# Attention layer on eight cores: query and key terms spread by on-chip DMAs over rows with a step of 8, query rows brought by the turn product

## The chip, the cores and the metric

The kernel runs on all 8 cores of one Trainium2 chip, in two dies of four cores. The cores do not exchange data. Each core computes 256 query rows of one of the two batch entries, against all 1024 keys of that entry. The metric is the device time of the slowest core in microseconds; lower is better.

A core has five instruction queues that run side by side and meet only at semaphores: the tensor engine (PE; PEld are its weight loads), the vector engine (DVE), ScalarE (ACT), GpSimd (POOL) and SyncE (SP), which here only issues DMAs. Each queue runs its instructions in order. A DMA that is issued on SP, ACT or POOL is then carried out by the core's 16 DMA engines.

## What is computed

One layer on x of shape (2, 1024, 128): a layer norm, then causal attention with 16 heads of width 8, then a small dense product quantised to fp8, and the sum with x.

```python
x = L0_attn_x
xn = _layernorm(x, axis=-1)
# attention, 16 heads of 8
Q, K, V = heads(xn @ WQ), heads(xn @ WK), heads(xn @ WV)
score = jnp.einsum('bhqd,bhkd->bhqk', Q, K) / jnp.sqrt(D_K) + mask
score = jnp.exp(score - jnp.max(score, axis=-1, keepdims=True))
score = score / jnp.sum(score, axis=-1, keepdims=True)
out = jnp.einsum('bhqk,bhkd->bhqd', score, V)
x = x + out.transpose(0, 2, 1, 3).reshape(B, S, E) @ WO + fp8_dense(xn)
```

## The kernel before

**Terms.** Queries and keys are fp32. So that the score products can run in bf16, ScalarE and POOL cut each into three bf16 parts (`parts`, high, middle, low; `cut_part` on ScalarE at L496, `take_rest` and `take_low` on POOL at L437 and L441). Of the nine products of parts, six are kept: the `TERMS`. One score product then contracts, for each head, 6 terms x 8 dimensions = 48 rows, and three more rows in which the negative row maximum (again as three bf16 parts) meets ones. For this the parts have to be copied to the right partitions of two tiles: `kr`, the keys, in two chunks n of 512 keys each, and `qz`, the queries.

**How the terms get there.** All copies are DMAs. A part of the queries is stored to the HBM tensor `q_terms` once for each of its terms (`store_queries`, SP); when all three stores have landed, two loads of 48 rows bring it to `qz` (L377, SP). The high and middle parts of the keys are stored to the HBM tensor `k_parts` (`store_keys`, on SP for chunk 0, on ScalarE for chunk 1), then loaded with the source repeated 3 or 2 times (`load_keys`, two loads of 24 or 16 rows for each part and chunk, SP). The low part goes straight from `parts` to `kr` (`load_low_keys`, two DMAs of 8 rows a chunk, issued by POOL at L340). The first score products of a chunk wait in `wait_rows(n)` for all key rows of the chunk and all query rows.

**Stages.** After the norm, the transposes and the projections, the heads are taken in four groups g of four heads. Each group has two passes:

- `A`: 9 banks of PSUM with raw scores (`max_scores`, L771 for groups 1 to 3, plus the causal mask as one more product at L775); the vector engine reduces each bank to row maxima (L620, L617). Group 0's maxima come from an fp32 product of `qk` and `q_first` (L765), which needs no terms.
- The maxima are joined and cut (`join_max`, `take_max_rest`, `take_max_low`, vector engine). `turn_max` (L787) transposes them on the tensor engine: 16 products of 64 columns with the 3 parts as weights. Two copies per group (`write_max`, L546 on ScalarE, L350 on the vector engine for a half of group 3) put the 3 rows of each half into `qz`.
- Then 5 `scores` steps (L820, mask at L826), each followed by the exponential on ScalarE (L535), and 5 `values` steps (L839).

`PLAN` fixes one order of these operations for the tensor engine. It begins with the nine banks of group 0 and the products for V, then `A 1 0`, `turn 0`, `A 1 1` to `A 1 4`, `scores 0`, `A 1 5` and so on; `A 1 0` waits for chunk 0 of the keys and `A 1 5` for chunk 1. Banks of `A`, turns, the dense product and the transposes of the outputs share a ring of three PSUM banks, so the tensor engine runs at most that far ahead of the vector engine. In the products of `A` all 128 rows of the array hold weights (`qz[:, h, ...]` is zero in the other half), and four products fill four blocks of 32 columns.

POOL quantises the dense product's operands (L407 to L431) after its key loads; the dense product (L850) waits for that.

## Time and profile before

| what | us |
|---|---|
| median of 3 runs | 90.19 |
| lowest and highest run | 88.94, 90.22 |
| span of the profiled execution, slowest core (core 3) | 87.0 |
| spans of the eight cores | 83.9 to 87.0 |
| tensor engine busy (774 products) | 58.4 |
| vector engine busy | 40.2 |
| ScalarE busy | 35.0 |
| POOL busy | 31.9 |

The span runs from the first to the last instruction of one core, so the time of a run is a little longer than it. All times are in microseconds from the start of the span. A line of the timeline gives the start, the duration, the engine (SPq, ACTq and POOL with DMA_DIRECT2D are DMA issues), the line of the kernel, what is written and read with its shape, how many instructions are merged into it, and in brackets how long the engine idled before it and what ended that. Products on the tensor engine overlap, so the distance from one start to the next says more than a duration.

### The profile page before, as it was taken

The page shows a single profiled execution, that of the slowest core. Times are in us where ns is not written, and L with a number is a line of the kernel's source. Part 1 is how long each engine was busy: PE and PEld are TensorE (multiplying, and loading weights), DVE is VectorE, ACT ScalarE, POOL GpSimd, SP SyncE. Part 2 cuts the span into 40 slices and gives each one's busy share as a digit, 9 for nine tenths or more (in the row PEclk, how much of TensorE's full clock was granted, in tenths as well). Part 3 has the DMA queues.
Part 4 walks back from the last instruction along what each step waited for, and adds up shares of the span by engine and source line. Part 5 has one row for each costly group of instructions (what it writes and reads, how often), then busy time and mean ns, then how long its engine had stood idle before and what let it go on. Part 6 is the DMA issues. An engine that isn't in the chain of part 4 may idle for free.

```text
span 87.0 us, 2211 instructions; the slowest of 8 cores (83.9 to 87.0 us)
## 1 busy us (share of the span) xinstructions
PE 58.4 (67%) x774; PEld 30.4 (35%) x774; DVE 40.2 (46%) x122; ACT 35.0 (40%) x53; POOL 31.9 (37%) x50
## 2 busy tenths in 40 slices
PE   2990588899994000038600499999999999899360
PEld 1320244344783000022100144354555565565140
DVE  2673956448763000009600068497698767003220
ACT  0331198582005000005130031475867589898120
POOL 5930733489770037779878720000000003000000
PEclk9999975999999995555555555599999999999965
DMA  0681500444453211111111000000000000000001
GB/s 0 182 194 47 121 0 1 138 134 104 132 132 114 83 77 79 79 56 60 53 53 45 4 0 0 8 0 0 8 0 0 8 0 8 4 8 0 0 0 60
DMA packets 4778, 4.33 MB, mean 50 GB/s; under 512 B 992, under 2 KB 4448, under 8 KB 4608
## 3 DMA queue, kind: packets, MB, share of 16 engines
q1 hardware_dynamic: 3184, 3.02, 11.1%
q10 hardware_dynamic: 1392, 0.92, 4.0%
q0 software_dynamic: 192, 0.26, 1.1%
q8 instruction: 6, 0.10, 0.5%
q14 instruction: 4, 0.03, 0.1%
HBM read 2.89 MB, written 1.05 MB: 45 GB/s over the span
## 4 chain that ended last, share of the span: by engine, by line
DMA 38%; PE 34%; ACT 10%; POOL 5%; issue 5%; DVE 4%; SPq 1%; ACTq 0%; DVEq 0%; POOLq 0%
DMA kr<-k_parts 20%; PE ps L839 11%; DMA k_parts<-parts 11%; PE ps L771 9%; DMA xs<-xk 8%; PE ps L820 6%; POOL rest L437 4%; PE ps L775 4%; ACT probs L535 3%; ACT parts L496 3%; ACT L508 1%; DVE xn L306 1%; POOL parts L441 1%; PE ps L798 1%; PE ps L882 1%
## 5 line engine op out<-in xcount | busy, mean ns | idle before, releaser
L620 DVE TENSOR_REDUCE half_max<-ps 128x1 f32<-128x512 f32 (+2 forms) x40 | 22.0, 580 | 27.1 <-PE ps L771 14.0
L771 PE MATMUL ps<-kr,qz 128*32 128x512 bf16 (+3 forms) x144 | 12.7, 409 | 18.0 <-DMA kr<-k_parts 17.6
L535 ACT ACTIVATE probs<-ps 128x1024 f32<-128x1024 f32 (+1 forms) x20 | 18.2, 938 | 15.9 <-PE ps L826 15.7
L839 PE MATMUL ps<-probs,vr 128*32 128x256 f32 (+7 forms) x256 | 12.0, 301 | 0.0
L771 PEld LDWEIGHTS ps<-kr,qz 128*32 128x32 bf16 x144 | 3.7, 102 | 21.5 <-issue 20.5
L546 ACT ACTIVATE qz<-ps 3x512 bf16<-3x512 f32 x7 | 4.1, 588 | 12.6 <-PE ps L787 12.5
L765 PE MATMUL ps<-qk,q_first 128*128 128x512 f32 (+3 forms) x24 | 8.7, 498 | 0.7 <-DVE q_first L601 0.7
L461 POOL TENSOR_TENSOR dense_bias<-dense,bias_sb 128x256 bf16<-128x256 bf16 x1 | 0.7, 669 | 22.2 <-DVE dense L666 22.2
L820 PE MATMUL ps<-qz,kr 64*128 64x256 bf16 (+7 forms) x128 | 8.2, 238 | 0.4 <-ACT probs L535 0.2
L693 PE MATMUL ps<-idle 128*128 128x512 bf16 x14 | 4.8, 518 | 1.6 <-DVE idle L556 1.6
L775 PE MATMUL ps<-mask,strip_eye 128*128 128x128 bf16 x32 | 5.7, 242 | 0.0
L765 PEld LDWEIGHTS ps<-qk,q_first 128*128 128x128 f32 x24 | 4.0, 190 | 3.9 <-issue 3.6
L839 PEld LDWEIGHTS ps<-probs,vr 128*32 128x32 f32 x256 | 4.7, 110 | 1.8 <-issue 0.3
L820 PEld LDWEIGHTS ps<-qz,kr 64*128 64x128 bf16 x128 | 3.2, 97 | 5.0 <-issue 4.4
L703 PE MATMUL ps<-consts,xn 128*128 128x128 f32 x10 | 2.5, 348 | 3.3 <-DVE xn L306 3.3
L775 PEld LDWEIGHTS ps<-mask,strip_eye 128*128 128x128 bf16 x32 | 2.4, 100 | 6.2 <-issue 5.9
L826 PE MATMUL ps<-strip_eye,mask 64*128 64x64 bf16 x64 | 4.5, 199 | 0.0
L437 POOL TENSOR_TENSOR rest<-qk,parts 128x512 f32<-128x512 f32 (+1 forms) x3 | 3.2, 1053 | 2.9 <-ACT parts L496 2.8
L671 DVE RECIPROCAL sums_inverse<-ps 128x8 f32<-128x8 f32 x4 | 0.8, 208 | 6.9 <-PE ps L798 6.8
L711 PE MATMUL ps<-xnT,w_sb 128*128 128x512 f32 (+1 forms) x6 | 3.7, 712 | 0.2 <-ACT xnT L483 0.2
L391 POOL MEMSET kr<- 128x4096 f32 x1 | 3.5, 3511 | 0.4 <-POOLq L886 0.4
L703 PEld LDWEIGHTS ps<-consts,xn 128*128 128x128 f32 x10 | 1.7, 176 | 5.4 <-issue 5.1
(79 smaller groups left out, 76.7 us busy)
## 6 DMA issues: line engine op xcount, KB each, us to landing
kr<-k_parts SPq DMA_DIRECT2D x4, 192.0 KB
kr<-k_parts SPq DMA_DIRECT2D x4, 128.0 KB
qz<-q_terms SPq DMA_DIRECT2D x2, 192.0 KB
xs<-xk ACTq DMA_DIRECT2D x1, 256.0 KB, 4.2
xs<-xk SPq DMA_DIRECT2D x1, 256.0 KB, 6.6
k_parts<-parts SPq DMA_DIRECT2D x2, 128.0 KB, 1.9
k_parts<-parts ACTq DMA_DIRECT2D x2, 128.0 KB, 5.8
kr<-parts POOLq DMA_DIRECT2D x4, 64.0 KB, 5.1
```

The costliest lines, as they stand in the source:

```text
L437: pool.tensor_tensor(rest[:, CUTS[n]], qk[:, CUTS[n]], parts[:, 0, CUTS[n]], ALU.subtract).then_inc(rest_ready, 1)
L535: act.activation(probs[:, n % P_RING, :].rearrange("p (b c) -> p b c", b=2)[:, :, 0:used], ps_scores[:, n % S_RING, :, 0:used], ACT.Exp, s ...
L546: write_max(op[1], h, lambda to, bank: act.activation(to, bank, ACT.Copy), ps_a[:, u % A_RING, :]).then_inc(max_rows[h], 1)
L620: last = dve.tensor_reduce(flat[:, at:at + 1], bank[:, col:col + 128 * tiles], AX.X, ALU.max, negate=True)
L693: pe.matmul(ps[:, 7, :], idle[:, 0:128], idle[:], start=True, stop=True)
L703: last = pe.transpose(ps[:, TURN_BANKS[n], i * 128:(i + 1) * 128], xn[:, first + i, :], const("eye"))
L765: last = pe.matmul(bank[:, col:col + tiles * 128], q_first[:, s, :, :].rearrange("p j r -> p (j r)"), qk[:, SQ + first * 128:SQ + (first + ...
L771: last = pe.matmul(bank[STRIP * n:STRIP * (n + 1), col:col + tiles * 128], qz[:, h, pair, STRIP * s:STRIP * (s + 1)], tile_keys(pair, firs ...
L775: last = pe.matmul(bank[:, col:col + 128], strip_eye[:], mask[:], start=False, stop=col == masked[-1], skip_group_check=True)
L820: pe.matmul(banks[:, h, at:at + width(t)], tile_keys(2 * g + a, t)[rows], qz[rows, h, 2 * g + a, STRIP * t:SQ], start=(at == 0), stop=Fals ...
L826: last = pe.matmul(banks[:, h, col:col + 2 * width(t)].rearrange("p (a q) -> p a q", a=2)[:, :, 0:STRIP], mask[rows, :], strip_eye[rows, 0 ...
L839: last = pe.matmul(ps_out[32 * j:32 * j + 32, STRIP * t:SQ], vr[:, t, VC * (J * g + j):VC * (J * g + j) + VW], probs[:, n % P_RING, at:at ...
```

## The change

The HBM tensors `k_parts` and `q_terms` go, with their stores and loads. Each term of a part is now copied by one DMA from the 128 partitions of `parts` to 16 partitions of the new tile `qt` or of `kr`: rows i, i+8, i+16, ..., one for each of 16 rows of the term. The rows are thus ordered by dimension and half, with eight slots each: six terms, and slots 6, 7 and 14 for the maxima (`MAX_ROWS`). Query terms make 6 DMAs of 64 KB, key terms 12 of 128 KB, all issued by SP.

`qt` holds the query terms without maxima and has one copy of the pairs (`qz` lost its half index). The products of `A` for groups 1 to 3 now take 64 rows of `qt` and `kr` into 32 columns, and the mask is four products of that form in place of one of 128x128. `turn_max` starts with two products that bring the 512 columns of query rows from `qt` into the bank through the identity, then adds the maxima, whose weights are now 64 columns wide with zeros (`HALF`) around the three parts. One copy per group (`write_queries`, by ScalarE for groups 0 to 2, by the vector engine for group 3) writes the whole 128 rows of `qz`, which the `scores` products read.

POOL sets `max_parts` to zero at the start, the vector engine sets `qt` (half the size of the old `qz`) to zero.

```diff
@@ -42,11 +42,12 @@
...
-K_TERMS = [slice(0, 3), slice(3, 5), slice(5, 6)]
-Q_TERMS = [slice(1, 6, 2), slice(0, 5, 4), slice(2, 3)]
+K_TERMS = [(0, 1, 2), (3, 4), (5,)]
+Q_TERMS = [(1, 3, 5), (0, 4), (2,)]
...
-ROWS = TERMS * DK
+MAX_ROWS = [6, 7, 14]
...
@@ -195,13 +193,14 @@
...
-        qz = sb("qz", [128, 2, PAIRS, SQ], bf16)
+        qt = sb("qt", [128, PAIRS, SQ], bf16)
+        qz = sb("qz", [128, PAIRS, SQ], bf16)
...
-        max_parts = sb("max_parts", [128, NG, NS, NP], bf16)
+        max_parts = sb("max_parts", [128, NG, NS, HALF], bf16)
...
@@ -309,46 +306,26 @@
...
-        def term_rows(h, terms):
-            return slice(HALF * h + NP + DK * terms.start, HALF * h + NP + DK * terms.stop)
-        def store_queries(eng, p):
+        def spread_queries(eng, p):
...
-            dst = q_terms[Q_TERMS[p]].rearrange("i a t -> a i t")
-            eng.dma_start(dst, parts[:, p, 0:SQ].unsqueeze(1).broadcast_to(list(dst.shape))).then_inc(q_stored[p], 16)
-        def store_keys(eng, p, n):
+            for i in Q_TERMS[p]:
+                eng.dma_start(qt[i:128:8, :, :].rearrange("p a t -> p (a t)"), parts[:, p, 0:SQ]).then_inc(q_loaded, 16)
+        def spread_keys(eng, p, n):
...
-            eng.dma_start(k_parts[p, n].rearrange("e (a t) -> (e a) t", a=PAIRS), parts[:, p, CUTS[n + 1]]
-                          ).then_inc(k_stored[p][n], 16)
-        def load_keys(eng, p, n):
-            eng.wait_ge(k_stored[p][n], 16)
-            terms = K_TERMS[p].stop - K_TERMS[p].start
-            for h in range(2):
-                src = k_parts[p, n, DK * h:DK * (h + 1), :]
-                eng.dma_start(kr[term_rows(h, K_TERMS[p]), n, :, :].rearrange("p a t -> p (a t)"),
-                              src.unsqueeze(0).broadcast_to([terms] + list(src.shape))).then_inc(k_loaded[n], 16)
-        def load_low_keys(eng, n):
-            eng.wait_ge(part_ready[NP - 1], n + 2)
-            for h in range(2):
-                eng.dma_start(kr[term_rows(h, K_TERMS[NP - 1]), n, :, :].rearrange("p a t -> p (a t)"),
-                              parts[HALF * h:HALF * (h + 1), NP - 1, CUTS[n + 1]]).then_inc(k_low_loaded[n], 16)
+            for i in K_TERMS[p]:
+                eng.dma_start(kr[i:128:8, n, :, :].rearrange("p a t -> p (a t)"), parts[:, p, CUTS[n + 1]]
+                              ).then_inc(k_loaded[n], 16)
         def tile_keys(pair, t, tiles=1):
...
-        def write_max(g, h, copy, bank):
-            rows = slice(HALF * h, HALF * h + NP)
-            return copy(qz[rows, h, 2 * g:2 * g + 2, :].rearrange("p a (s r) -> p a s r", s=NS),
-                        bank[rows, :].rearrange("p (s a r) -> p a s r", s=NS, a=2))
+        def write_queries(g, copy, bank):
+            return copy(qz[:, 2 * g:2 * g + 2, :].rearrange("p a (s r) -> p a s r", s=NS),
+                        bank.rearrange("p (s a r) -> p a s r", s=NS, a=2))
...
@@ -363,22 +340,17 @@
-            store_queries(sp, 0)
-            store_keys(sp, 0, 0)
-            store_queries(sp, 1)
-            store_keys(sp, 1, 0)
-            store_queries(sp, 2)
+            sp.wait_ge(qt_zero, 1)
+            spread_queries(sp, 0)
             sp.wait_ge(rows_set, 1)
-            load_keys(sp, 0, 0)
-            for p in range(NP):
-                sp.wait_ge(q_stored[p], 16)
-            sp.wait_ge(qz_zero, 1)
-            for h in range(2):
-                sp.dma_start(qz[term_rows(h, slice(0, TERMS)), h, :, :].rearrange("p a t -> p (a t)"),
-                             q_terms.rearrange("i (h d a) t -> h i d (a t)", h=2, d=DK)[h]).then_inc(q_loaded, 16)
-            load_keys(sp, 1, 0)
-            load_keys(sp, 0, 1)
-            load_keys(sp, 1, 1)
+            spread_keys(sp, 0, 0)
+            spread_queries(sp, 1)
+            spread_keys(sp, 1, 0)
+            spread_queries(sp, 2)
+            spread_keys(sp, 0, 1)
+            spread_keys(sp, 2, 0)
+            spread_keys(sp, 1, 1)
+            spread_keys(sp, 2, 1)
...
@@ -389,6 +361,7 @@
             pool.memset(kr[:].rearrange("p n a t -> p (n a t)").bitcast(fp32), BF16_ONES).then_inc(rows_set, 1)
+            pool.memset(max_parts[:].rearrange("p g s c -> p (g s c)").bitcast(fp32), 0.0).then_inc(max_zero, 1)
...
@@ -446,9 +419,7 @@
...
             take_rest(2)
-            load_low_keys(pool, 0)
             take_low(2)
-            load_low_keys(pool, 1)
...
@@ -515,9 +486,7 @@
...
             cut_part(0, 2)
-            store_keys(act, 0, 1)
             cut_part(1, 2)
-            store_keys(act, 1, 1)
...
@@ -539,12 +508,11 @@
             for op in PLAN:
...
-                elif op[0] == "turn":
+                elif op[0] == "turn" and op[1] in TURN_ON_ACT:
...
                     act.wait_ge(bank_ready, u + 1)
-                    for h in range(0 if op[1] in EVEN_ON_ACT else 1, 2):
-                        write_max(op[1], h, lambda to, bank: act.activation(to, bank, ACT.Copy), ps_a[:, u % A_RING, :]
-                                  ).then_inc(max_rows[h], 1)
+                    write_queries(op[1], lambda to, bank: act.activation(to, bank, ACT.Copy), ps_a[:, u % A_RING, :]
+                                  ).then_inc(max_rows, 1)
...
@@ -624,18 +592,19 @@
             def join_max(g):
...
+                dve.wait_ge(max_zero, 1)
...
-                dve.tensor_tensor(max_parts[:, g, :, 0], halves[0], halves[1], ALU.min).then_inc(max_joined, 1)
+                dve.tensor_tensor(max_parts[:, g, :, MAX_ROWS[0]], halves[0], halves[1], ALU.min).then_inc(max_joined, 1)
...
@@ -742,9 +710,8 @@
             def wait_rows(n):
-                pe.wait_ge(k_loaded[n], 32 * 2)
-                pe.wait_ge(k_low_loaded[n], 32)
-                pe.wait_ge(q_loaded, 32)
+                pe.wait_ge(k_loaded[n], 16 * TERMS)
+                pe.wait_ge(q_loaded, 16 * TERMS)
...
@@ -767,26 +734,38 @@
...
                         for n in range(J):
-                            h, pair = n // 2, 2 * g + n % 2
+                            rows, pair = slice(HALF * (n // 2), HALF * (n // 2 + 1)), 2 * g + n % 2
...
-                                             qz[:, h, pair, STRIP * s:STRIP * (s + 1)], tile_keys(pair, first, tiles),
+                                             qt[rows, pair, STRIP * s:STRIP * (s + 1)], tile_keys(pair, first, tiles)[rows],
                                              start=(m == 0), stop=ends, skip_group_check=True)
                 for col in masked:
-                    last = pe.matmul(bank[:, col:col + 128], strip_eye[:], mask[:], start=False,
-                                     stop=col == masked[-1], skip_group_check=True)
+                    if g == 0:
+                        last = pe.matmul(bank[:, col:col + 128], strip_eye[:], mask[:], start=False,
+                                         stop=col == masked[-1], skip_group_check=True)
+                    else:
+                        for n in range(J):
+                            rows = slice(HALF * (n // 2), HALF * (n // 2 + 1))
+                            last = pe.matmul(bank[STRIP * n:STRIP * (n + 1), col:col + 128], strip_eye[rows, 0:STRIP], mask[rows, :],
+                                             start=False, stop=col == masked[-1], skip_group_check=True)
                 last.then_inc(bank_ready, 1)
             def turn_max(g):
...
                 wait_bank(u)
+                pe.wait_ge(q_loaded, 16 * TERMS)
+                for h in range(2):
+                    half = slice(HALF * h, HALF * (h + 1))
+                    pe.matmul(ps_a[half, u % A_RING, :], ident[:, half],
+                              qt[:, 2 * g:2 * g + 2, :].rearrange("p a (s r) -> p s a r", s=NS), start=True, stop=False,
+                              skip_group_check=True)
                 pe.wait_ge(max_ready, g + 1)
                 for s in range(NS):
                     for h in range(2):
-                        heads = slice(HALF * h, HALF * (h + 1))
-                        last = pe.matmul(ps_a[HALF * h:HALF * h + NP, u % A_RING, HALF * s:HALF * (s + 1)],
-                                         max_parts[:, g, s, :], ident[:, heads], start=(s == 0), stop=(s == NS - 1),
-                                         skip_group_check=True)
+                        half = slice(HALF * h, HALF * (h + 1))
+                        last = pe.matmul(ps_a[half, u % A_RING, HALF * s:HALF * (s + 1)], max_parts[:, g, s, :], ident[:, half],
+                                         start=False, stop=(s == NS - 1), skip_group_check=True)
                 last.then_inc(bank_ready, 1)
...
```

## Rows read from the trace of the kernel before

**Rows 1.** Busy time by stretch, slowest core, with the columns in the first line

```profile
core 3: us, PE busy (x) PEld busy (x) DVE busy (x) ACT busy (x) POOL busy (x), PEclk, DMA share, GB/s
...
15.60:27.00 11.40, 11.35 (x50) 6.83 (x50) 7.24 (x18) 3.90 (x8) 8.43 (x10) 1.00 0.43 118
27.00:38.40 11.40, 0.01 (x2) 0.03 (x1) 0.02 (x1) 0.60 (x1) 5.24 (x12) 0.73 0.23 86
38.40:42.75 4.35, 3.94 (x43) 1.49 (x43) 3.21 (x5) 1.18 (x2) 3.60 (x7) 0.50 0.14 57
42.75:48.98 6.23, 0.00 (x0) 0.03 (x1) 0.19 (x1) 1.02 (x1) 5.32 (x7) 0.50 0.10 41
48.98:57.73 8.75, 8.75 (x122) 3.68 (x124) 5.43 (x15) 3.08 (x3) 1.24 (x3) 0.59 0.01 2
57.73:66.27 8.54, 8.54 (x192) 4.60 (x193) 6.85 (x20) 5.94 (x8) 0.00 (x0) 1.00 0.01 2
...
70.67:74.94 4.27, 4.03 (x103) 2.35 (x100) 2.73 (x12) 4.08 (x6) 0.67 (x1) 1.00 0.03 6
```

**Rows 2.** Timeline of the tensor engine: the two products behind a wait

```profile
38.40 0.62 PE L771 MATMUL ps<-kr,qz 128*32 128x512 bf16 x4 [11.39 <-DMA kr<-k_parts]
...
48.98 0.62 PE L771 MATMUL ps<-kr,qz 128*32 128x512 bf16 x4 [6.24 <-DMA kr<-k_parts]
```

**Rows 3.** Instructions on tile `kr`: issue ns min/median/max, and DMA landing

```profile
L333 SPq DMA_DIRECT2D kr<-k_parts x8: 617/678/864, 19.3 to 31.5; - x8
...
DMA to landing us min/median/max: 3.2/5.1/8.4
```

**Rows 4.** Instructions on tensor `k_parts`: issue ns min/median/max, and DMA landing

```profile
L324 SPq DMA_DIRECT2D k_parts<-parts x2: 319/320/320, 16.3 to 18.3; - x2
...
DMA to landing us min/median/max: 1.7/2.2/9.2
```

**Rows 5.** Timeline of ScalarE: start, duration, what was done

```profile
13.84 0.42 ACT L496 ACTIVATE parts<-qk 128x256 bf16<-128x256 f32 x1
...
15.10 0.60 ACT L483 ACTIVATE xnT<-ps 128x512 f32<-128x512 f32 x1 [0.25 <-PE ps L703]
...
20.83 0.63 ACT L496 ACTIVATE parts<-rest 128x512 bf16<-128x512 f32 x1 [1.39 <-POOL rest L437]
...
39.54 1.20 ACT L546 ACTIVATE qz<-ps 3x512 bf16<-3x512 f32 x2 [11.83 <-PE ps L787]
```

**Rows 6.** Timeline of POOL: start, duration, what was done, idle time ahead

```profile
18.38 1.15 POOL L441 TENSOR_TENSOR parts<-rest,parts 128x512 bf16<-128x512 f32 x1 [0.24 <-ACT parts L496]
...
22.07 1.17 POOL L441 TENSOR_TENSOR parts<-rest,parts 128x512 bf16<-128x512 f32 x1
...
31.51 0.54 POOL L409 TENSOR_SCALAR f_a<-f_a 128x128 f32<-128x128 f32 x1 [5.76 <-issue]
...
49.80 0.72 POOL L431 TENSOR_TENSOR x_fp<-f_c,f_a 128x256 bf16<-128x256 f32 x1
```

**Rows 7.** Timeline of the tensor engine at full clock, behind both waits

```profile
58.24 0.65 PE L839 MATMUL ps<-probs,vr 128*32 128x64 f32 x16
58.70 0.40 PE L771 MATMUL ps<-kr,qz 128*32 128x512 bf16 x4
59.03 0.23 PE L775 MATMUL ps<-mask,strip_eye 128*128 128x128 bf16 x1
59.19 0.40 PE L771 MATMUL ps<-kr,qz 128*32 128x384 bf16 x8
59.53 0.28 PE L775 MATMUL ps<-mask,strip_eye 128*128 128x128 bf16 x2
...
66.21 0.40 PE L787 MATMUL ps<-ident,max_parts 128*3 128x64 bf16 x16
66.54 0.28 PE L820 MATMUL ps<-qz,kr 64*128 64x128 bf16 x4
...
70.97 0.28 PE L850 MATMUL ps<-w_fp,x_fp 128*128 128x128 bf16 x2
```

More of the change, by code:

```diff
@@ L76 @@
 OUT_LAG = 0
-EVEN_ON_ACT = (0, 1, 2)
+TURN_ON_ACT = (0, 1, 2)
 WARM = 14
@@ L172, in sem @@
             return ctx.enter_context(nc.semaphore(name))
-        k_parts = nc.dram_tensor("k_parts", (NP - 1, 2, 2 * DK, PAIRS * S // 2), bf16, kind="Internal").ap()
-        q_terms = nc.dram_tensor("q_terms", (TERMS, 128, SQ), bf16, kind="Internal").ap()
         consts = sb("consts", [128, NCONST], fp32)
@@ L246, in layer_kernel @@
         vr_set = sem("vr_set")
-        qz_zero = sem("qz_zero")
+        qt_zero = sem("qt_zero")
+        max_zero = sem("max_zero")
         half_set = sem("half_set")
@@ L265, in layer_kernel @@
         rest_ready = sem("rest_ready")
-        k_stored = [[sem(f"k_stored{p}_{n}") for n in range(2)] for p in range(NP - 1)]
-        q_stored = [sem(f"q_stored{p}") for p in range(NP)]
         q_loaded = sem("q_loaded")
         k_loaded = [sem(f"k_loaded{n}") for n in range(2)]
-        k_low_loaded = [sem(f"k_low_loaded{n}") for n in range(2)]
         bank_ready = sem("bank_ready")
@@ L275, in layer_kernel @@
         max_ready = sem("max_ready")
-        max_rows = [sem(f"max_rows{h}") for h in range(2)]
+        max_rows = sem("max_rows")
         scores_ready = sem("scores_ready")
@@ L558, in _ @@
             dve.memset(half_max[:], -MASKED).then_inc(half_set, 1)
-            dve.memset(qz[:].rearrange("p h a t -> p (h a t)").bitcast(u32), 0).then_inc(qz_zero, 1)
+            dve.memset(qt[:].rearrange("p a t -> p (a t)").bitcast(u32), 0).then_inc(qt_zero, 1)
             def take_stats(tiles):
@@ L648, in _ @@
                     steps_left = []
-                if unit[0] == "turn" and g in EVEN_ON_ACT:
+                if unit[0] == "turn" and g in TURN_ON_ACT:
                     continue
@@ L662, in _ @@
                 elif unit[0] == "turn":
-                    write_max(g, 0, dve.tensor_copy, bank).then_inc(max_rows[0], 1)
+                    write_queries(g, dve.tensor_copy, bank).then_inc(max_rows, 1)
                 elif unit[0] == "dense":
@@ L732, in wait_used @@
                 if UNITS[u][0] == "turn":
-                    for h in range(2):
-                        pe.wait_ge(max_rows[h], UNITS[u][1] + 1)
+                    pe.wait_ge(max_rows, UNITS[u][1] + 1)
                 else:
@@ L820, in scores @@
                             pe.matmul(banks[:, h, at:at + width(t)], tile_keys(2 * g + a, t)[rows],
-                                      qz[rows, h, 2 * g + a, STRIP * t:SQ], start=(at == 0), stop=False, skip_group_check=True)
+                                      qz[rows, 2 * g + a, STRIP * t:SQ], start=(at == 0), stop=False, skip_group_check=True)
                 for col, t in step_pieces(step):
```

6 lines of the change are left out of this document (3 added, 3 removed).

## The prediction

> **What bounds the kernel now.** I read the stretches first [rows 1], then the tensor engine's idle time [rows 2], then the queues behind it [rows 3 to 6]. The reader should see three regimes in rows 1. Up to 27.00 the tensor engine is full (11.35 of 11.40 us) at a granted clock of 1.00, that is 2.4 GHz. From 27.00 to 38.40 it does nothing (0.01 us), and again from 42.75 to 48.98; rows 2 say what ends both waits: the DMA that loads `kr` (11.39 and 6.24 us). In the waits the clock falls to 0.50 (1.2 GHz), and it is still 0.50 in the 4.35 us between them and 0.59 on average in the 8.75 us behind them. From 57.73 on it is 1.00 again and the tensor engine never waits (8.54 of 8.54 us). No other engine is full in the two waits: the vector engine is at 0.02 and 0.19 us. So two DMA waits of 17.6 us and the slow clock behind them are what the change can win; after 57.73 the tensor engine's instructions are the limit.
>
> Why the loads are late: in both waits the DMA share is only 0.23 and 0.10 at 86 and 41 GB/s [rows 1], so 3.7 and 1.6 of 16 DMA engines work, at 23 to 26 GB/s each. The queue is short of parallel engines, not of bytes. A round trip through HBM (`store_keys`, then `load_keys` with one more wait) stands ahead of it.
>
> **The transfers after the change.** Removed are the stores and loads through `k_parts` and `q_terms`. Added are 6 query transfers of 64 KB and 12 key transfers of 128 KB, all on SP and all from 128 source rows to 16 destination rows. `A 1 0` and the turn need Q and chunk 0 of the keys: in SP's order the 15th transfer, K(2,0), is the last of these, 1.57 MB in; the 18th, K(2,1), completes chunk 1 at 1.97 MB.
>
> *When the data are there.* The first part is cut at 14.26, the middle part of the last chunk at 21.46 [rows 5], the low parts of chunks 0 and 1 at 19.53 and 23.24 [rows 6]. The last becomes about 22.7, because POOL no longer issues its two key loads ahead of it.
>
> *Issue on SP.* The trace has no such transfer. An SP issue took 0.32 us for a store from 128 rows [rows 4] and 0.62 to 0.86 for a load into `kr` [rows 3]. I take 0.45, nearer to the store, whose 128-row side is the same, with 0.05 between issues. By data and queue: Q(0) from 14.34 to 15.8, K(0,0) to 17.8, Q(1) and K(1,0) to 19.8, Q(2) to 20.3, K(0,1) to 21.8, K(2,0) to 22.3, K(1,1) to 23.3, K(2,1) to 23.8. Each issue waits for its data with all later ones behind it; from K(1,0) on the queue is later than its data, except for K(1,1) at most, so the waits hold nothing up.
>
> *Landing.* Stores took 2.2 us in the median [rows 4], the on-chip key loads 3.2 to 8.4, median 5.1, beside the jammed ones [rows 3]. From 15.6 to 27.0 a share of 0.43 moved 118 GB/s, 17 GB/s for each busy engine [rows 1]. With 16 engines at 17 GB/s the 1.97 MB need 7.2 us, less than the 9.4 us over which they are issued, so I take 3 us: chunk 0 at 25.3, chunk 1 at 26.8. The cover is the group-0 maxima and the V products, which hold the tensor engine to 27.0 either way. Both waits go. With landing at 5.1 they still do (27.4); the cover ends when chunk 0 lands after 27.0.
>
> The Trainium skill, "DMA: Bandwidth & Descriptors", section "Why a DMA increments its semaphore by 16 and not by 1", says that a transfer runs on the largest count up to 16 that divides the slowest dimension of both sides. The old key loads repeat a block 3 or 2 times as that dimension, the new ones have 16 and 128 rows; the shares of 0.23 and 0.10 in rows 1 agree. By it all 16 engines work, the sum stays as above and rival 3 below falls.
>
> **The clock, with the waits gone.** Everything from 38.40 to 57.73 then starts at 27.0 without a pause and, as in all full stretches of rows 1, at 1.00. Its 4.35 + 8.75 = 13.1 us shrink, but not by half, since the vector engine is next: its maxima of these 14 banks cost 3.21 + 0.19 + 5.43 = 8.8 us busy in these stretches, about 1 more behind them. On the tensor engine the block's units, at the intervals of [rows 7], come to about 8.5 us. Two banks may be outstanding when the turn begins, so I take 9.8 us, between 8.8 (vector engine without a gap) and 13.1 (clock stays low). Gain 3.3.
>
> **Smaller parts.**
> - *Turn.* Two products of 512 columns are new: 0.22 to 0.55 us, since four side by side take 0.33 to the next start [rows 7]. Its 16 small products get 64 weight columns in place of 3; they took 0.33, and 16 products with 32 weight columns take 0.46 (58.24 to 58.70). So +0.35 to +0.68 per turn, I take 0.5. The first turn lies in the block that the vector engine bounds; three count: +1.5.
> - *Masks of groups 1 to 3.* One 128-column product of 0.16 us that changes the array's division [rows 7] becomes four in the division of the product before. A bank in eight pieces takes 0.34, in four 0.33, so four more instructions cost little more than their columns. I take 0.09 each; with the first half under the vector engine, -0.4, between 0 and -1.
> - *Copies.* A copy of 3 rows costs ScalarE 0.60 us (two in 1.20), one of 128 rows 0.60 [rows 5]; each turn now has one copy in place of two. ScalarE is on the path only behind the last turn (4.08 of 4.27 us busy from 70.67 [rows 1]): -0.5, between 0 and -0.6.
> - *Nothing:* the new waits of the turn and of `join_max` (both met long before), ScalarE's two store issues (it waits for V anyway), the vector engine's smaller memset and POOL's new one (both ahead of the first data). POOL's quantisation ends at 50.5 with a pause of 5.76 us behind its DMA issues [rows 6]; the dense product is issued at 70.97 [rows 7], some 20.5 us earlier after the change, 50.5. Without the pause and the issues POOL ends near 43; if the pause stays, near 48.5.
>
> **Sum.** Span 87.0 - 11.4 - 6.2 - 3.3 + 1.5 - 0.4 - 0.5 = 66.7 us. The median of the runs is 90.19, 3.2 above the span (the lowest, 88.94, is 1.9 above). 66.7 + 3.2 = **69.9 us**.
>
> **Rivals.**
> 1. *The transfers come late.* At 0.81 us from issue to issue (0.86 at most [rows 3]) the 15th is out at 14.34 + 12.2 = 26.5 and lands at 28.7 (2.2 us) to 31.6 (5.1). The wait is then 1.7 to 4.6 us, and if the clock falls in it as it did in rows 1, the 3.3 us go too: 71.6 to 77.8, middle 74. For it: the key loads' issue times; against: stores from 128 rows issued in 0.32.
> 2. *The new tiles do not run side by side.* Now the four products of a bank share all 128 rows; afterwards two use the upper and two the lower 64 rows, all into one PSUM bank. If pairs take turns, a bank needs 512 columns more. Four products took 0.40 us at full clock [rows 7], 0.62 at half [rows 2], the same number of extra column times: +0.22. The 13 banks behind the block pay 2.9 us, the 14 in it 3.1 less the 1.3 of slack: 69.9 + 4.7 = 74.6. No row shows two row halves in one bank; the score products put theirs in two banks. The Trainium skill, "TensorEngine Tiling (Array Packing)", section "Restrictions and Gotchas", states that different row tiles cannot access the same PSUM bank at the same time. That is this rival, 74.6 by it against 69.9; no row here decides it.
> 3. *The stepped destination is served by few engines* (the other side). The old loads, with 24 destination rows, ran on 1.6 to 3.7. At two engines of 25 GB/s, 1.97 MB from 15 us on end at 54: 5 us after the present 48.98, so about 95. It decides below some 58 GB/s (1.97 MB in 34 us). Against it: the old source repeated a block, the new has 128 rows like the stores.
>
> **Chances.** Forecast 0.62, rival 1 0.15, rival 2 0.15, rival 3 0.05, something faster than all bounds 0.03. The first two rivals and the forecast are all far below 90, so the sign is nearly certain: faster 0.95, same 0.01, slower 0.04 (2% is about what a measurement can tell here; the runs before spread over 1.4%). Range: down to 66.0 with the cheap ends (block 8.8, turn +0.35, masks -1, 1.9 around the span: 66.7 - 1.0 - 0.5 - 0.6 - 1.3 = 63.3, not all at once), up to 77 for rivals 1 and 2.
>
> **What would show it.** No DMA wait over 1 us ahead of the products into `ps` from `kr`, with their first one near 27; a granted clock of 1.00 from there to the output products; the turn near 0.8 us; POOL's pause gone. A first such product after 29 is rival 1; bank intervals of 0.55 at full clock are rival 2; a DMA share near 0.1 with SP done is rival 3.

## The result and the profile after

The changed kernel takes 68.09 us (median of 4 runs, 67.13 to 68.88); the kernel before took 89.78 beside it (4 runs, 88.94 to 90.22). The ratio is 0.752, with a 95% interval of 0.744 to 0.760, taken from the runs in which no die ran at a lowered clock. The profiled execution took 67.13 us, with spans of 64.1 to 65.6 us on the eight cores; core 7 is the slowest.

First the stretches of core 7, cut at the same instructions as [rows 1]: the fp32 products under which the transfers run, the block from the first product of `kr` to turn 1, turn 1 to turn 2, and turn 3 to the last outputs.

```profile
core 7: us, PE busy (x) PEld busy (x) DVE busy (x) ACT busy (x) POOL busy (x), PEclk, DMA share, GB/s
16.77:28.05 11.28, 11.28 (x51) 6.80 (x51) 8.04 (x17) 3.42 (x7) 8.71 (x12) 1.00 0.60 159
28.05:36.99 8.94, 8.51 (x190) 4.31 (x189) 8.49 (x22) 5.30 (x6) 7.25 (x13) 1.00 0.08 24
36.99:45.38 8.39, 8.39 (x212) 4.80 (x213) 6.82 (x20) 5.21 (x7) 5.47 (x8) 1.00 0.02 4
51.51:60.30 8.79, 8.02 (x207) 4.88 (x207) 2.09 (x9) 7.13 (x10) 0.67 (x1) 1.00 0.02 5
```

The two idle stretches of [rows 1] have no counterpart: the tensor engine is busy for 11.28 of 11.28 us and then goes straight on. The granted clock is 1.00 (2.4 GHz) in every stretch, where it was 0.50 to 0.73 from 27.00 to 57.73. In the block the vector engine is busy for 8.49 of 8.94 us. The tensor engine shows 8.51 there, but its products come slower than they can, as the next lines show. The DMA share ahead of the block is 0.60 at 159 GB/s: 9.6 of 16 engines, 16.6 GB/s for each.

The tensor engine's timeline shows the two places that answer to [rows 2], with the last V product ahead of the first:

```profile
26.11 2.00 PE L688 MATMUL ps<-w_sb,xnT 128*128 128x128 f32 x16
28.05 0.40 PE L738 MATMUL ps<-kr,qt 64*32 64x512 bf16 x4
...
29.01 1.75 PE L738 MATMUL ps<-kr,qt 64*32 64x512 bf16 x16
30.58 0.24 PE L749 MATMUL ps<-mask,strip_eye 64*32 64x128 bf16 x4
...
31.18 0.40 PE L738 MATMUL ps<-kr,qt 64*32 64x512 bf16 x4
```

Neither product of chunk 0 (28.05) nor of chunk 1 (31.18) carries idle time, where [rows 2] had 11.39 and 6.24 us. Between them four banks take 1.57 us (29.01 to 30.58), 0.39 each, where a bank takes 0.22 behind turn 1 (38.40 to 38.62 below). That fits the ring of three banks: the tensor engine keeps the vector engine's pace. The transfers from SP's side (start, duration of the issues) and their landing times, against [rows 3]:

```profile
15.44 1.86 SPq L312 DMA_DIRECT2D qt<-parts  x3
...
25.14 1.16 SPq L318 DMA_DIRECT2D kr<-parts  x2
...
27.03 0.55 SPq L318 DMA_DIRECT2D kr<-parts  x1
...
L318 SPq DMA_DIRECT2D kr<-parts x12: 532/561/1342, 17.4 to 27.0; - x12
...
DMA to landing us min/median/max: 2.2/2.4/3.2
```

The 15th transfer, which completes chunk 0, is issued at 25.14 and lands at about 25.14 + 2.4 = 27.5 (the landing time counts from the start of the issue); the tensor engine gets to its product at 28.05. Chunk 1 lands at about 29.4, 1.8 us ahead of 31.18.

**Where the 20 us are.** The same cut can be made on each core. Medians over the eight cores of one profiled execution each:

| stretch, us | before | after | gain |
|---|---|---|---|
| start to the end of the V products | 26.66 | 27.26 | -0.6 |
| wait for chunk 0 | 11.2 | 0 | 11.2 |
| block: first product of `kr` to turn 1, without waits | 12.45 | 9.05 | 3.4 |
| wait for chunk 1 | 6.27 | 0 | 6.3 |
| turn 1 to the end | 29.0 | 28.75 | 0.25 |
| span | 85.35 | 65.1 | 20.25 |

The gains sum to 20.55; the medians of parts need not add up to that of the whole.

### The profile page after: what moved, and what is told of

Its sections match the earlier page's. It is cut to its first block, busy times and chain, and to the rows that moved or that the text cites. A ratio compares the mean times of both kernels' runs of the same rounds, so it can differ in the third digit from the quotient of the medians.

```text
span 65.6 us, 2354 instructions; the slowest of 8 cores (64.1 to 65.6 us)
## 1 busy us (share of the span) xinstructions
PE 54.3 (83%) x854; PEld 30.1 (46%) x854; DVE 39.6 (60%) x122; ACT 32.2 (49%) x49; POOL 30.5 (47%) x47
## 4 chain that ended last, share of the span: by engine, by line
PE 64%; DMA 12%; DVE 8%; issue 7%; ACT 3%; SPq 1%; DVEq 0%; ACTq 0%
PE ps L818 16%; PE ps L732 13%; DMA xs<-xk 12%; PE ps L738 9%; PE ps L799 9%; DVE half_max L588 3%; PE ps L688 3%; PE ps L672 3%; PE ps L777 2%; DVE q_first L569 2%; PE ps L760 2%; PE ps L767 2%; PE ps L749 1%; PE ps L680 1%; PE ps L805 1%
## 5 line engine op out<-in xcount | busy, mean ns | idle before, releaser
L738 PE MATMUL ps<-kr,qt 64*32 64x512 bf16 (+3 forms) x144 | 9.6, 328 | 0.3 <-DVE half_max L588 0.2
L799 PE MATMUL ps<-qz,kr 64*128 64x256 bf16 (+7 forms) x128 | 7.6, 225 | 0.1
L662 PE MATMUL ps<-idle 128*128 128x512 bf16 x14 | 5.9, 615 | 1.6 <-DVE idle L524 1.6
L738 PEld LDWEIGHTS ps<-kr,qt 64*32 64x32 bf16 x144 | 3.0, 90 | 4.7 <-issue 3.9
L535 DVE BATCH_NORM_STATS2 stats<-xs 128x6 f32<-128x128 f32 x10 | 2.3, 280 | 4.7 <-DMA xs<-xk 3.6
L454 ACT ACTIVATE xnT<-ps 128x512 f32<-128x512 f32 (+1 forms) x3 | 1.6, 524 | 5.3 <-PE ps L672 5.3
L662 PEld LDWEIGHTS ps<-idle 128*128 128x128 bf16 x14 | 1.9, 144 | 4.9 <-issue 4.9
L303 POOL TENSOR_SCALAR xn<-xs,moments,rstd 128x128 f32<-128x128 f32 x2 | 1.8, 883 | 5.1 <-DVE rstd L547 5.1
L749 PE MATMUL ps<-mask,strip_eye 64*32 64x128 bf16 x96 | 3.9, 216 | 0.0
L471 ACT ACTIVATE vr<-ps 128x512 f32<-128x512 f32 x2 | 1.2, 601 | 5.5 <-PE ps L688 5.5
```

The costliest lines, as they stand in the source:

```text
L535: last = dve.bn_stats(stats[:, t, :], xs[:, t, :])
L662: pe.matmul(ps[:, 7, :], idle[:, 0:128], idle[:], start=True, stop=True)
L738: last = pe.matmul(bank[STRIP * n:STRIP * (n + 1), col:col + tiles * 128], qt[rows, pair, STRIP * s:STRIP * (s + 1)], tile_keys(pair, firs ...
L749: last = pe.matmul(bank[STRIP * n:STRIP * (n + 1), col:col + 128], strip_eye[rows, 0:STRIP], mask[rows, :], start=False, stop=col == maske ...
L799: pe.matmul(banks[:, h, at:at + width(t)], tile_keys(2 * g + a, t)[rows], qz[rows, 2 * g + a, STRIP * t:SQ], start=(at == 0), stop=False, ...
```

## The experiments

The changed kernel ran twice more as the measure for the others, on two chips.

> The changed kernel once more, as the yardstick for the runs beside it. All theories: 67 to 68.5 us, first product from `kr` right behind the V products (near 28), no DMA wait.

> The changed kernel, as the yardstick for the two runs beside it: 67 to 68.5 us.

Measured: 67.78 us (ratio 0.767, 0.762 to 0.772) and 67.84 (0.762, 0.753 to 0.770). The cores' median from the first product of `kr` to the end was 37.70 and 37.74, in the first execution 37.86. This stretch excludes the head of the kernel, whose length scatters (the first product of `kr` starts at 26.05 to 28.53 over the cores of these three executions), so small effects are read from it below. No core of the three executions waited for chunk 0, but on the closest (core 6 of the first of the two) it landed only 0.3 us ahead of its product. Chunk 1 was late once: core 3 of that execution waited 0.44 us for it. Its last transfer took 4.4 us to land there, and 3.8 to 4.4 on 7 of the 24 cores, against 2.3 to 2.4 on the others. The cover of the transfers is nearly used up.

### What made the old transfers late

Only the loads are changed, in the kernel before: each term by a transfer of its own from 8 rows of HBM to 8 rows of `kr`, in place of one transfer that repeats the source 3 or 2 times. The trip through HBM stays.

```diff
-                src = k_parts[p, n, DK * h:DK * (h + 1), :]
-                eng.dma_start(kr[term_rows(h, K_TERMS[p]), n, :, :].rearrange("p a t -> p (a t)"),
-                              src.unsqueeze(0).broadcast_to([terms] + list(src.shape))).then_inc(k_loaded[n], 16)
+                for i in range(K_TERMS[p].start, K_TERMS[p].stop):
+                    eng.dma_start(kr[term_rows(h, slice(i, i + 1)), n, :, :].rearrange("p a t -> p (a t)"),
+                                  k_parts[p, n, DK * h:DK * (h + 1), :]).then_inc(k_loaded[n], 16)
...
-                pe.wait_ge(k_loaded[n], 32 * 2)
+                pe.wait_ge(k_loaded[n], 32 * 5)
```

> Kernel before, with one edit: each key load that repeated its source 3 or 2 times is cut into one load per term, 8 rows from 8 rows, still from HBM, still in SP's order; queries and everything else as before. Theory E (few engines): the loads now run on 8 engines, so they are bound by their issue, 20 at about 0.65 us; chunk 0 comes near 30 in place of 38.4, chunk 1 near 36 in place of 49, and the time falls to 74 to 79. Rival H (the round trip through HBM): the bytes and the trips are the same, so 88 to 90.

Measured: 77.56 us (ratio 0.876, 0.867 to 0.885). The tensor engine's first product of `kr` on core 4, and the stretches of its wait and of the block behind it:

```profile
33.54 0.62 PE L770 MATMUL ps<-kr,qz 128*32 128x512 bf16 x4 [7.45 <-DMA kr<-k_parts]
```

```profile
26.10:33.50 7.40, 0.00 (x0) 0.00 (x0) 0.00 (x0) 0.60 (x1) 0.54 (x1) 0.82 0.51 131
33.50:46.00 12.50, 12.07 (x158) 5.01 (x158) 8.60 (x18) 4.96 (x6) 9.90 (x19) 0.56 0.07 26
```

In the wait the share is 0.51 at 131 GB/s, against 0.23 at 86 and 0.10 at 41 in [rows 1]: 8.2 engines in place of 3.7 and 1.6, at 16 GB/s for each. The second wait is gone on all cores. This edit, on its own, brings 12 of the 22 us between the two kernels. It makes more transfers of the same bytes over the same way, so it was the form of the transfers that held the queue, and the share says how: few engines were busy at a time. Loads were not lacking in either queue: the last one was issued at 31.5 in the kernel before [rows 3], long before its waits ended, and at 27.6 here. The edit also makes 20 loads of 8, and no run separates their number from their rows. The expectation was right on the time but not on the way there: it had the loads bound by their issue, at 0.65 us each, and chunk 0 at 30. An issue of 8 rows took 0.30 us in the median, the last issue ended at 27.9 on core 4, and chunk 0 came at 33.5, so the wait is for landing. The Trainium skill, "DMA: Bandwidth & Descriptors", section "Why a DMA increments its semaphore by 16 and not by 1", gives a transfer the largest number of engines up to 16 that divides the slowest dimension of both sides; 8 rows against a repeat of 3 or 2 agrees with the shares.

Next the other half: the changed kernel with its 16-row transfers, but from HBM. The keys' parts are stored first (chunk 0 on SP, chunk 1 on ScalarE); on SP all stores of chunk 0 now stand ahead of the key loads, and all loads of chunk 0 ahead of those of chunk 1.

```diff
+        def store_keys(eng, p, n):
+            eng.wait_ge(part_ready[p], n + 2)
+            eng.dma_start(k_parts[p, n], parts[:, p, CUTS[n + 1]]).then_inc(k_stored[p][n], 16)
         def spread_keys(eng, p, n):
-            eng.wait_ge(part_ready[p], n + 2)
+            eng.wait_ge(k_stored[p][n], 16)
...
-                eng.dma_start(kr[i:128:8, n, :, :].rearrange("p a t -> p (a t)"), parts[:, p, CUTS[n + 1]]
-                              ).then_inc(k_loaded[n], 16)
+                eng.dma_start(kr[i:128:8, n, :, :].rearrange("p a t -> p (a t)"),
+                              k_parts[p, n].rearrange("(r a) t -> r (a t)", a=PAIRS)).then_inc(k_loaded[n], 16)
```

> Changed kernel, but the keys take the round trip through HBM again: each key part is stored to HBM in one transfer (chunk 0 by SP, chunk 1 by ScalarE), then loaded to the same 16 rows with a step of 8, once per term. Theory E (the old loads were slow because each ran on 2 or 3 of 16 DMA engines): no change, within 0.7 us of the changed kernel, since the loads still run on 16 engines; chunk 0 lands by about 27, before the V products end. Rival H (the round trip through HBM itself was the cause): chunk 0 comes at least 2 us after 28, 70 us or more.

Measured: 70.42 us (68.99 to 72.19), too scattered for a ratio. The profiled execution took 68.99. Its two products on core 6, and the landing times on `kr`:

```profile
29.09 0.40 PE L751 MATMUL ps<-kr,qt 64*32 64x512 bf16 x4 [1.40 <-DMA kr<-k_parts]
...
33.07 0.40 PE L751 MATMUL ps<-kr,qt 64*32 64x512 bf16 x4 [0.79 <-DMA kr<-k_parts]
```

```profile
L325 SPq DMA_DIRECT2D kr<-k_parts x12: 508/558/589, 21.4 to 28.3; - x12
...
DMA to landing us min/median/max: 2.7/4.5/4.7
```

A landing takes 4.5 us where the copy on the chip takes 2.4, and the waits come back, each of 0.31 to 1.95 us, at least one on every core. From the end of the V products to the end the cores' median is 39.5 us, against 37.6 for the changed kernel on the same chip. So with transfers of 16 rows the way through HBM costs 1.9 us. Neither expectation fits: the round trip costs more than the 0.7 us of theory E, but chunk 0 came at 26.9 to 29.1 and not at the 30 of its rival, and the cost is a small part of the gain. The split kernel has a wait of 7.1 us left (cores' median); how that divides between its eight-row loads, its query loads and its stores was not separated.

### What a wait costs at this place

Here the prediction's first rival is brought about: K(2,0) is held back on SP by a wait for later work. One kernel waits for the two V copies:

```diff
+            sp.wait_ge(v_copied, 2)
             spread_keys(sp, 2, 0)
```

The other waits, at the same place, for the quantised weights of the dense product:

```diff
+            sp.wait_ge(w_quantised, 1)
             spread_keys(sp, 2, 0)
```

> Changed kernel, but SP holds back the last key transfer of chunk 0 until the V products are copied (about 28.8), so that chunk 0 lands near 31.3 and the tensor engine waits about 3 us. Theory L (lateness costs its length, the clock stays): 3.2 us above the changed kernel. Rival C (the clock falls in the wait or behind it): up to 4 us more, that is up to 7 us above.

> Changed kernel, but SP holds back the last key transfer of chunk 0 until POOL has quantised the dense weights (about 31.5), so that chunk 0 lands near 34 and the tensor engine waits about 6 us. Theory L (the clock stays): 6 us above the changed kernel. Rival C (the clock falls to 0.50 and stays there for a while behind the wait, as before the change): the block behind it takes up to 13.1 in place of 8.9 us, so 8 to 10 us above.

Measured: 72.59 us (ratio 0.815, 0.799 to 0.830) and 75.31 (0.847, 0.838 to 0.856). Stretches with the wait, the low clock and the recovery; first core 6 of the shorter hold, then core 2 of the longer one:

```profile
28.70:32.10 3.40, 0.03 (x4) 0.04 (x4) 0.29 (x1) 0.60 (x1) 2.66 (x7) 1.00 0.29 78
32.10:36.20 4.10, 4.04 (x52) 1.73 (x56) 2.94 (x5) 0.60 (x1) 3.35 (x7) 0.59 0.25 69
36.20:41.80 5.60, 5.34 (x140) 2.78 (x133) 5.34 (x16) 4.09 (x4) 4.84 (x6) 0.99 0.01 4
```

```profile
27.60:33.20 5.60, 0.04 (x1) 0.01 (x1) 0.20 (x1) 0.60 (x1) 4.53 (x9) 0.92 0.18 48
33.20:39.20 6.00, 5.92 (x80) 2.49 (x82) 3.94 (x7) 1.62 (x2) 4.95 (x8) 0.51 0.18 46
39.20:44.20 5.00, 4.47 (x114) 2.32 (x110) 4.84 (x14) 3.07 (x3) 2.68 (x5) 1.00 0.02 5
```

The clock is high through most of the wait and falls behind it, to 0.59 and 0.51, on all eight cores. Over the cores the waits were 3.3 and 6.1 us (medians), and from the first product of `kr` to the end it took 38.73 and 39.08, against 37.70 to 37.74 without a wait: 1.0 and 1.3 to 1.4 us more. So the rival to the stated theory is right in kind, the clock falls; but in the longer hold its fall costs less than the 2 to 4 us that the rival gave it. In these lines the slow clock lasts for 4 to 6 us and is then back at 0.99 to 1.00. Behind it the vector engine is the full one (5.34 of 5.60 and 4.84 of 5.00 us), as in the undisturbed block, so part of what the tensor engine loses probably lies in time that it would have waited for the vector engine; no run separates this from what the other engines finished during the wait. In the kernel before, the second wait fell into the middle of the block, the clock was low on both sides of it, and the block without its wait was 3.4 us longer than after.

The clock also dips in the head of the changed kernel. More idle products at the start (`WARM = 14` to `WARM = 22`) were meant to cover that.

> Changed kernel with 22 in place of 14 idle products at the start, so that the tensor engine is busy until about 8.5 us and the pause before the first transposes (from 6.1-7.7 to 8.7-10.6 on the cores) shrinks to a microsecond or so. Theory C (the stretch of half clock between 8 and 16 us on every core follows from that pause, and sets which core is last): the stretch goes, the first product from `kr` comes at 26 to 26.5 on all cores, 0.7 to 1.5 us faster. Rival X (the data of x set the start, the clock there costs nothing): within 0.3 us.

Measured: 68.09 us (ratio 0.768, 0.762 to 0.773) beside 67.84 on the same chip, so no gain; the first product of `kr` came at 27.67 in the median of the cores, not at 26 to 26.5. The granted clock in 40 slices of the span, first core 0 of the unedited kernel on this chip, then cores 0 and 3 of the edited one:

```profile
PEclk9999996579999999999999999999999999999955
```

```profile
PEclk9999999997569999999999999999999999999965
...
PEclk9999999999999999999999999999999999999985
```

Core 0 has its dip three slices later, in the fp32 products, and core 3 has none. Of the eight cores three lost it; on the others it moved, as on core 0.

### Whether the smaller tiles run side by side

The second rival said that tiles of two row halves take turns in one bank. Two kernels go back in steps. The first has only the mask as one 128x128 product again:

```diff
                 for col in masked:
-                    if g == 0:
-                        last = pe.matmul(bank[:, col:col + 128], strip_eye[:], mask[:], start=False,
-                                         stop=col == masked[-1], skip_group_check=True)
-                    else:
...
+                    last = pe.matmul(bank[:, col:col + 128], strip_eye[:], mask[:], start=False,
+                                     stop=col == masked[-1], skip_group_check=True)
```

The second has that and the score products over all 128 rows. A maximum is then one over the summed scores of two heads; it only shifts the exponent, and the number of products and columns is the same.

```diff
-                                             qt[rows, pair, STRIP * s:STRIP * (s + 1)], tile_keys(pair, first, tiles)[rows],
+                                             qt[:, pair, STRIP * s:STRIP * (s + 1)], tile_keys(pair, first, tiles),
```

> Changed kernel with only the mask of groups 1 to 3 as one 128x128 product again; the score products stay in 64-row tiles. Theory D (changes of division count): each masked bank pays a change to 128 rows, 0.1 us and more for each of 24 masks' 15 banks, 1 to 2.5 us slower than the changed kernel, with 0.16 us from mask to next product as before. Rival I (instructions count, some 30 ns each): 72 instructions fewer, up to 1.5 us faster.

> Changed kernel, but the score products for the maxima of groups 1 to 3 use all 128 rows and the mask is one 128x128 product, the form of the kernel before; a product then sums two heads, so the maxima are not those of the reference. Theory D (what counts is how often the array's division changes): the masks cost 1.4 us more behind the first block and the way from output products back to these products 0.5 us less, so about 0.9 us slower than the changed kernel, 68 to 69. Rival N (the tiles do not matter, the gain is all in the transfers): within 0.4 us. Rival S (products of two row halves into one bank take turns): 3 to 5 us faster than the changed kernel.

Measured: 69.72 us (ratio 0.787, 0.781 to 0.793) with the mask alone and 68.39 (0.772, 0.766 to 0.778) with both, beside 67.78 for the changed kernel. First product of `kr` to the end: 39.24 and 39.01, against 37.70, so 1.5 and 1.3 us more. The two kernels differ by only 0.2 there; most of the 1.3 us between their times lies ahead of it (the product starts at 27.67 and at 26.54 in the median). The tensor engine behind turn 1, unedited (core 7), then with both edits (core 4), then with the mask alone (core 6); the start of the next line minus that of a line is its price:

```profile
37.82 0.64 PE L818 MATMUL ps<-probs,vr 128*32 128x64 f32 x16
38.40 0.40 PE L738 MATMUL ps<-kr,qt 64*32 64x512 bf16 x4
38.62 0.23 PE L749 MATMUL ps<-mask,strip_eye 64*32 64x128 bf16 x4
38.68 0.39 PE L738 MATMUL ps<-kr,qt 64*32 64x384 bf16 x8
38.90 0.28 PE L749 MATMUL ps<-mask,strip_eye 64*32 64x128 bf16 x8
39.01 0.39 PE L738 MATMUL ps<-kr,qt 64*32 64x256 bf16 x8
```

```profile
38.31 0.64 PE L811 MATMUL ps<-probs,vr 128*32 128x64 f32 x16
38.77 0.40 PE L738 MATMUL ps<-kr,qt 128*32 128x512 bf16 x4
39.10 0.23 PE L742 MATMUL ps<-mask,strip_eye 128*128 128x128 bf16 x1
39.26 0.40 PE L738 MATMUL ps<-kr,qt 128*32 128x384 bf16 x8
```

```profile
39.17 0.65 PE L811 MATMUL ps<-probs,vr 128*32 128x64 f32 x16
39.74 0.40 PE L738 MATMUL ps<-kr,qt 64*32 64x512 bf16 x4
40.07 0.23 PE L742 MATMUL ps<-mask,strip_eye 128*128 128x128 bf16 x1
40.23 0.40 PE L738 MATMUL ps<-kr,qt 64*32 64x384 bf16 x8
```

Four products of 512 columns take 0.22 us to the next start (38.40 to 38.62), and 512 columns at 2.4 GHz are 512 / 2400 = 0.213 us. So all four run side by side in one bank, two from each row half, and the rival falls. The Trainium skill, "TensorEngine Tiling (Array Packing)", section "Restrictions and Gotchas", says that different row tiles cannot access the same PSUM bank at the same time; these tiles write different partitions of a bank, and the measurement decides against it here.

The lines show something else, which the prediction did not price. Where the division of the array changes from one line to the next, the next start comes about 0.11 us later: a bank takes 0.22 us ahead of a mask of its own division, and 0.33 ahead of a 128x128 mask (39.10 - 38.77 and 40.07 - 39.74). The values step takes 0.58 and 0.57 ahead of the 64x32 products, and 0.46 ahead of the old 128x32 products, whose division is its own. The kernel with the mask alone pays at both places, which is why this stretch is longer in it than with both edits. The Trainium skill, "TensorEngine Tiling (Array Packing)", section "Key Properties", says that changing the tiling mode drains the engine; these intervals agree.

### What the query rows cost in the turn

The two 512-column products that bring the query rows are left out of the turn. The scores then lack the queries, so the output is another; the work is that of the changed kernel without these products.

```diff
-                pe.wait_ge(q_loaded, 16 * TERMS)
-                for h in range(2):
-                    half = slice(HALF * h, HALF * (h + 1))
-                    pe.matmul(ps_a[half, u % A_RING, :], ident[:, half],
-                              qt[:, 2 * g:2 * g + 2, :].rearrange("p a (s r) -> p s a r", s=NS), start=True, stop=False,
-                              skip_group_check=True)
...
-                                         start=False, stop=(s == NS - 1), skip_group_check=True)
+                                         start=(s == 0), stop=(s == NS - 1), skip_group_check=True)
```

> Changed kernel without the two 512-column products that bring the query rows into the turn's bank (so the score products miss the query terms and the output is not the reference's). What the trace shows as 0.22 to 0.34 us ahead of each turn's small products: theory P (they lie on the tensor engine's path in three turns): 0.7 to 1.0 us faster than the changed kernel. Rival Q (they fill time in which the tensor engine would wait for the maxima or the vector engine): less than 0.3 us.

> Once more without the two 512-column products ahead of each turn (query terms missing, so the output is not the reference's), now beside the changed kernel on the same chip. Theory P (on the tensor engine's path in three turns): 0.7 to 1.0 us faster. Rival Q (they fill time in which the engine would wait): less than 0.3 us.

Measured: 67.33 us (ratio 0.757, 0.746 to 0.768; too wide to tell) and, beside 67.84 on one chip, 66.93 (0.756, 0.751 to 0.760, against 0.762, 0.753 to 0.770). The intervals overlap, so the time alone does not settle it. The first product of `kr` to the end tells more: 37.42 against 37.74, 0.3 us. A turn of the unedited kernel (core 7), then of this one (core 3):

```profile
36.99 0.41 PE L760 MATMUL ps<-qt,ident 128*64 128x512 bf16 x2
37.20 0.44 PE L767 MATMUL ps<-ident,max_parts 128*64 128x64 bf16 x16
37.58 0.28 PE L799 MATMUL ps<-qz,kr 64*128 64x128 bf16 x4
```

```profile
45.64 0.44 PE L761 MATMUL ps<-ident,max_parts 128*64 128x64 bf16 x16
46.02 0.29 PE L793 MATMUL ps<-qz,kr 64*128 64x128 bf16 x4
```

A turn takes 0.59 us with them and 0.38 without; before it was 0.33 [rows 7]. The two products run side by side at 0.21 us, again the time of 512 columns, and the 64 weight columns add 0.05. Three turns thus spend 0.6 us on the query rows, of which only 0.3 reach the end, between the 0.7 to 1.0 of one expectation and the less than 0.3 of the other.

## Why the prediction was right or wrong

**Both waits go: right, with less to spare than said.** The first product of `kr` starts behind the V products on every core. The landing was close (2.4 us median, 3 taken), and so was the rate for each engine (16.6 GB/s, 17 taken). The step that missed is SP's pace: an issue took 0.56 us in the median and 0.62 from start to start, not 0.45 + 0.05. The 15th issue ended at 25.7 and not at 22.3. Of these 3.4 us, 2.3 are the pace (10.2 us from the first issue to the end of the 15th, 8.0 said) and 1.1 the later start, at 15.44 and not at 14.34. Chunk 0 landed 0.5 us ahead of its product, not 1.7 us ahead of the end of the cover. At 0.62 the pace was over a third of the way from the 0.50 taken to the 0.81 of the first rival. The cover ended later too, at 28.05 on this core and not at 27.0.

**The head: not foreseen.** The V products end 0.6 us later than before, 1.1 on the slowest core (28.11 against 27.01). There the slowest load of x landed 7.6 us after its issue, 6.6 on the slowest core before; these loads were not changed. In three executions the changed kernel's first product of `kr` started at 26.05 to 28.53, a scatter that no step of the prediction had. Whether the change has a part in it stays open.

**The block: right in cause, too large in size.** The vector engine bounds it, as said: 8.49 of 8.94 us. Taken was 9.8, measured are 8.94 on core 7 and 9.05 in the median, near the lower bound of 8.8. One us of gaps was too much. The gain, 3.4 us in the cores' median, is all the same near the 3.3 said, because the old block was 12.45 us in the median and not 13.1. The clock of 1.00 held.

**Behind the block: sum too dear, by terms that all missed.** Forecast was +1.5 - 0.4 - 0.5 = +0.6 us; the cores' median is 0.25 shorter. By terms, on the two profiled cores:
- *Turn:* +0.26 each (0.59 against 0.33), +0.8 for three, not +1.5. The lower bound of +0.35 was still above it: the two products cost 0.21 and the wider weights 0.05, not 0.13.
- *Masks:* between two banks, a bank and its mask now take 0.28 us (38.40 to 38.68), against 0.49 [rows 7]. The double ones take 0.33 (38.68 to 39.01) against 0.55. Where something else follows the mask, 0.1 is saved. Turn 1 to turn 2 has 0.21 + 0.22 between banks and 0.13 + 0.11 + 0.09 ahead of something else, turn 2 to turn 3 has 0.21 + 0.22 and 0.11 + 0.11: -0.76 and -0.65, -1.4 together, not -0.4. The forecast named the change of division, but took 0.09 in place of 0.16 for a mask and nothing for the product ahead of it; measured, a mask costs 0.06 (38.62 to 38.68), and the product ahead of it 0.22 in place of 0.33.
- *A cost that was not in the sum:* the values step ahead of a bank, 0.58 against 0.46, five times: +0.6. The old score products had the division of the values step, the new ones do not. The two stretches are thus -0.76 + 0.26 + 3 x 0.12 = -0.14 and -0.65 + 0.26 + 2 x 0.12 = -0.15 us; measured, 8.55 became 8.39 and 6.30 became 6.13, 0.16 and 0.17 less.
- *Copies:* from turn 3 to the outputs 8.85 became 8.79 us, with a turn in it that is 0.26 longer. So copies and all else there gave 0.3, not 0.5.

**Sum and surroundings.** The span was put at 66.7 and came out at 65.6. To it 3.2 us were added for the time around the span, as the median of before stood to its profile; in the run profiled after, 67.13 - 65.6 = 1.5 lie there. That term set the median of some runs against the span of another: in every single run whose spans are known, of the kernel before too, time and longest span are 1.5 to 1.7 us apart. Of the 2.8 us between 69.9 and that run, 1.7 are this term and 1.1 the span; the median of 68.09 is 1.8 below the forecast. That the span came so close is partly luck, since three misses partly cancel: on the slowest core the block began 1.05 later than forecast, took 0.9 less, and turn 1 to the end took 1.3 less (28.6, where 29.3 + 0.6 was said). The sum for the low end of the range starts from the wrong number: its cheap ends include the time around the span, so they come off 69.9, not off 66.7, and give 66.5, not 63.3. The bound of 66.0 stands just below that.

**The rivals.** Late transfers (71.6 to 77.8): not here, but real, as the two held kernels show at 72.59 and 75.31. Their price was wrongly split: the wait costs its own length and 1.0 to 1.4 us, not the block's 3.3. Tiles in turns (74.6): out, four products in 0.22 us. Few engines (95): out, share 0.60. POOL's pause went as said; its timeline, the place of [rows 6] and the last quantised tile:

```profile
24.43 0.54 POOL L382 TENSOR_SCALAR f_a<-f_a 128x128 f32<-128x128 f32 x1 [0.16 <-issue]
...
42.78 0.75 POOL L404 TENSOR_TENSOR x_fp<-f_c,f_a 128x256 bf16<-128x256 f32 x1
```

5.76 us of pause have become 0.16, and POOL ends at 43.5 (43 said), well ahead of the dense product at 49.97.

## What to carry to other kernels

When an engine waits for a DMA queue at a low DMA share, count the busy engines (share x 16) and the bytes for each before counting bytes in all: here the form of the loads alone was worth over half the gain. What a wait costs beyond its length should be read from the work behind it; here the vector engine bounded that work, and the low clock cost 1.0 to 1.4 us. In a stretch that the tensor engine fills, look at the neighbours of every changed product, since a change of the array's division costs on both sides of it and can fall away at one place and appear at another.

## What was not expected of the hardware

- Products of 64x32 tiles from two row halves ran side by side into one PSUM bank: four of 512 columns in 0.22 us.
- A change of the array's division cost about 0.11 us from start to start: into the mask (0.33 against 0.22), out of it (0.16 against 0.06), and behind the fp32 values products (0.58 against 0.46).
- An SP issue from 128 rows to 16 rows took 0.56 us on the chip and as much from HBM (0.558), where a store of 128 rows took 0.32 [rows 4].
- In the waits of 3.4 and 5.6 us the granted clock was still 1.00 and 0.92 in the mean; it was low (0.59 and 0.51) in the 4.1 and 6.0 us of work behind them.
